# A graph transformer on one core: the hop stage's first two periods as written-out lists, with the MLP's last two down chunks among them

**Profile.** How to read it: one execution, slowest core, us unless ns; L and a number is a source line. 1 busy time by engine, 2 the same in 40 slices (tenths; PEclk the granted TensorE clock), 3 DMA queues, 4 the chain that set the end, 5 groups by cost and what they waited for, 6 DMA issues and landing times. The chain is left out here.

```text
span 1210.7 us, 36979 instructions
## 1 busy us (share of the span) xinstructions
PE 1181.6 (98%) x13418; PEld 1026.5 (85%) x13418; DVE 1001.9 (83%) x3878; ACT 815.8 (67%) x2791; POOL 638.0 (53%) x553
## 2 busy tenths in 40 slices
PE   8999999999999999999999999899999999999986
PEld 8778888787887999999999999688888888888875
DVE  7899989988887767767766774689999999999997
ACT  3799899898986222222222222788998898889984
POOL 6787878878764111211211130457766666667673
PEclk9899999999999999999999999899999999999999
DMA  5110010110001000000000000000100010000001
GB/s 183 50 54 28 28 54 28 47 35 28 28 2 38 8 0 0 0 0 0 0 0 0 0 2 8 10 11 28 37 29 29 28 46 29 29 29 28 29 20 46
DMA packets 15324, 31.79 MB, mean 26 GB/s; under 512 B 1600, under 2 KB 4672, under 8 KB 15168
## 3 DMA queue, kind: packets, MB, share of 16 engines
q1 hardware_dynamic: 12480, 25.96, 6.5%
q10 hardware_dynamic: 2688, 3.81, 0.9%
HBM read 21.38 MB, written 8.39 MB: 25 GB/s over the span
## 5 line engine op out<-in xcount | busy, mean ns | idle before, releaser
L1132 ACT ACTIVATE hid<-bank,b_folded 128x512 f32<-128x512 f32 x128 | 87.9, 689 | 242.0 <-PE bank L186 242.0
L1361 POOL TENSOR_TENSOR h_probs<-h_probs,shares 128x512 f32<-128x512 f32 x128 | 132.6, 1041 | 168.7 <-DVE shares L1864 168.4
L708 ACT ACTIVATE probs<-probs,least 128x128 f32<-128x128 f32 x512 | 198.2, 395 | 14.6 <-DVE least L812 12.3
L1697 ACT ACTIVATE h_probs<-h_probs,h_least 128x128 f32<-128x128 f32 x512 | 198.1, 396 | 4.0 <-DVE h_least L1852 3.7
L397 POOL TENSOR_TENSOR probs<-probs,a_shares 128x512 f32<-128x512 f32 x128 | 131.4, 1040 | 75.5 <-DVE a_shares L839 73.2
L1163 DVE CAST hid_hi<-hid 128x512 fp32r<-128x512 f32 x128 | 84.5, 660 | 75.4 <-ACT hid L1132 71.7
L1097 PE MATMUL bank<-w_hi,hid_hi 128*128 128x256 f32 x512 | 145.7, 285 | 0.0
L1097 PE MATMUL bank<-w_hi,hid_lo 128*128 128x256 f32 x512 | 144.8, 283 | 0.0
L1097 PE MATMUL bank<-w_lo,hid_hi 128*128 128x256 f32 x512 | 144.8, 283 | 0.0
L159 POOL TENSOR_SCALAR var_eps<-moments 128x4 f32<-128x4 f32 x16 | 3.6, 228 | 235.3 <-DVE moments L154 235.3
L1852 DVE CUSTOM_DVE_ANT_0 h_probs<-bank,fill 128x128 f32<-128x128 f32 x512 | 117.5, 285 | 9.8 <-DVE bank L1838 3.5
(11 more groups left out here) (154 smaller groups left out, 3522.8 us busy)
## 6 DMA issues: line engine op xcount, KB each, us to landing
xin<-x_in SPq DMA_DIRECT2D x16, 512.0 KB, 3.7
out<-y SPq DMA_DIRECT2D x31, 256.0 KB, 2.0
adj_sb<-adj_in SPq DMA_DIRECT2D x16, 256.0 KB, 3.9
h_adj_sb<-adj_in SPq DMA_DIRECT2D x16, 256.0 KB, 3.1
acts<-w ACTq DMA_DIRECT2D x2, 1024.0 KB, 12.2
rows<-vec_rows ACTq DMA_DIRECT2D x1, 640.0 KB, 7.6
acts<-wq ACTq DMA_DIRECT2D x1, 256.0 KB, 4.7
acts<-wk ACTq DMA_DIRECT2D x1, 256.0 KB, 5.0
```

The costliest lines, as they stand in the source:

```text
L708: last = nc.scalar.activation(probs[pair][:, j, h, :], probs[pair][:, j, h, :], ACT.Exp, scale=-1.0, bias=least[pair][:, j, h:h + 1], accu ...
L1132: nc.scalar.activation(hid[m % RING][:, :], (bank[m % RING] if of is None else of)[:, :], ACT.Gelu, bias=b1_folded[:, m:m + 1]).then_inc(g ...
L1361: nc.gpsimd.tensor_tensor(part, part, shares[slot % 2][:, :, :].unsqueeze(3) .broadcast_to([128, PAIR, KH, N]), ALU.mult).then_inc(normali ...
L1697: last = nc.scalar.activation(probs[pair][:, j, h, :], probs[pair][:, j, h, :], ACT.Exp, scale=-1.0, bias=least[pair][:, j * H + h:j * H + ...
```

**Starting point.**

| | us |
|---|---|
| median of three runs | 1212.04 |
| the profiled execution, its time | 1212.52 |
| its span in the trace | 1210.7 |
| TensorE (PE) busy | 1181.6 (98%) |
| VectorE (DVE) busy | 1001.9 (83%) |
| ScalarE (ACT) busy | 815.8 (67%) |
| GpSimd (POOL) busy | 638.0 (53%) |

**Computes.**

```python
# layer 0
x1  = x + (softmax(q @ k.T / sqrt(32) + where(adj > 0, 0.1 * adj * adj, -inf)) @ v) @ wo + bo
x2  = x1 + gelu(layernorm(x1) @ w1 + b1) @ w2 + b2          # 256 -> 1024 -> 256
# layer 1
q, k, v = x2 @ Wq.T + bq, x2 @ Wk.T + bk, x2 @ Wv.T + bv
pros = softmax(where(adj == 0, -16384.0, q @ k.T))
z = v
for _ in range(4):
    z = 0.9 * (pros @ z) + 0.1 * v
out = layernorm(x2 + z) * gamma + beta
```

**Patch.** The MLP's last group issues its ups 6 and 7 without downs between them, then the hop stage's first transposes, then downs 4 and 5. Downs 6 and 7 are issued from the hop stage's list. The hop stage's loop starts at t = 2, and periods up to t = 1 are written out for each engine in an order of their own (TensorE's and VectorE's beginnings are shown; ScalarE's and GpSimd's lists are cut). The buffer `h_probs0` moves to another place in SBUF.

```diff
                             up_chunk(g, m)
-                            if m >= 2:
+                            if m >= 2 and (nxt or m < MC - 2):
                                 down_chunk(g, m - 2)
...
-                        for m in (MC - 2, MC - 1):
+                        for m in ((MC - 2, MC - 1) if nxt else (MC - 4, MC - 3)):
                             down_chunk(g, m)
...
                     run(pe, group)
+                    mlp_end["down_chunk"] = down_chunk
...
-                probs = [sb(s, f"h_probs{i}", [128, PAIR, H, N]) for i in range(2)]
+                probs_behind = sb(s, "h_probs1", [128, PAIR, H, N])
+                sb(s, "under_w2", [128, PAIR, H, N])
...
+                probs = [sb(s, "h_probs0", [128, PAIR, H, N]), probs_behind]
...
-                PERIODS = range(-2, GROUPS - 1)
+                PERIODS = range(2, GROUPS - 1)
...
+                    down_chunk = mlp_end["down_chunk"]
+                    project(0, 2)
+                    project(0, 3)
+                    project(0, 4)
+                    project(0, 5)
+                    scores(0, 0)
+                    project(0, 6)
+                    down_chunk(GROUPS - 1, MC - 2)
+                    project(0, 7)
+                    project(1, 0)
+                    project(1, 1)
+                    down_chunk(GROUPS - 1, MC - 1)
+                    scores(0, 1)
+                    project(1, 2)
+                    project(1, 3)
+                    transpose_probs(0, 0)
+                    project(1, 4)
+                    transpose_probs(0, 1)
+                    transpose_probs(0, 2)
+                    project(1, 5)
+                    transpose_probs(0, 3)
+                    project(1, 6)
+                    scores(1, 0)
+                    forward(0, 0, 0)
+                    project(1, 7)
+                    back(0, 0, 0)
...
+                    keep_round(0, 0)
+                    keep_round(0, 1)
+                    mask_round(0, 0)
+                    keep_round(0, 2)
+                    mask_round(0, 1)
+                    values(0, 0)
+                    keep_round(0, 3)
+                    values(0, 1)
+                    mask_round(0, 2)
+                    invert_sums(0, 0)
+                    mask_round(0, 3)
+                    split_low_half(dve, 1, 0, hi_ready, lo_ready)
+                    invert_sums(0, 1)
+                    split_low_half(dve, 1, 1, hi_ready, lo_ready)
...
                     mlp_add_down(dve, GROUPS - 1)
...
```

More of the change, by code:

```diff
@@ L144, in graph_transformer @@
         tr = bank[4:6]
+        mlp_end = {}
         att_end = {}
@@ L1380, in root_one @@
                             .then_inc(one_rstd[j], 1)
+                    mask(0)
+                    mask(1)
+                    normalise_round(0, 0)
+                    normalise_round(0, 1)
+                    normalise_round(0, 2)
+                    normalise_round(0, 3)
+                    normalise_round(0, 4)
+                    normalise_round(0, 5)
+                    z_parts(0)
+                    normalise_round(0, 6)
+                    normalise_round(0, 7)
+                    normalise_round(1, 0)
                     for t in PERIODS:
@@ L1542, in back_one @@
                         transpose.then_inc(one_back[j], 1)
+                    down_chunk = mlp_end["down_chunk"]
[24 more added lines that the diff above has]
+                    back(0, 0, 0)
+                    project(2, 0)
+                    project(2, 1)
+                    transpose_probs(0, 4)
+                    forward(0, 0, 1)
+                    transpose_probs(0, 5)
+                    project(2, 2)
+                    back(0, 0, 1)
+                    transpose_probs(0, 6)
+                    project(2, 3)
+                    transpose_probs(0, 7)
+                    forward(0, 0, 2)
+                    forward(0, 1, 0)
+                    scores(1, 1)
+                    project(2, 4)
+                    back(0, 1, 0)
+                    project(2, 5)
+                    back(0, 0, 2)
+                    transpose_probs(1, 0)
+                    forward(0, 1, 1)
+                    forward(0, 0, 3)
+                    transpose_probs(1, 1)
+                    project(2, 6)
+                    transpose_probs(1, 2)
+                    back(0, 0, 3)
+                    transpose_probs(1, 3)
+                    project(2, 7)
+                    back(0, 1, 1)
+                    scores(2, 0)
+                    forward(1, 0, 0)
+                    forward(0, 1, 2)
                     for t in PERIODS:
@@ L1719, in copy_one @@
                             .then_inc(one_copied[j], 1)
+                    project(0, 2)
+                    project(0, 3)
+                    project(0, 4)
+                    project(0, 5)
+                    exponentials(0, 0)
+                    exponentials(0, 1)
+                    project(1, 0)
+                    project(1, 1)
+                    exponentials(0, 2)
+                    exponentials(0, 3)
+                    project(1, 2)
+                    exponentials(0, 4)
+                    project(1, 3)
+                    copy_probs(0, 0)
+                    exponentials(0, 5)
+                    copy_probs(0, 1)
+                    project(1, 4)
+                    copy_probs(0, 2)
+                    project(1, 5)
+                    copy_probs(0, 3)
+                    exponentials(0, 6)
+                    exponentials(0, 7)
+                    copy_hop(0, 0, 0)
+                    exponentials(1, 0)
+                    project(2, 0)
+                    project(2, 1)
+                    exponentials(1, 1)
+                    copy_hop(0, 0, 1)
+                    copy_probs(0, 4)
+                    copy_probs(0, 5)
+                    exponentials(1, 2)
+                    copy_probs(0, 6)
+                    copy_probs(0, 7)
+                    project(2, 2)
+                    exponentials(1, 3)
+                    project(2, 3)
+                    copy_hop(0, 1, 0)
+                    project(2, 4)
+                    copy_hop(0, 0, 2)
+                    exponentials(1, 4)
+                    exponentials(1, 5)
+                    copy_probs(1, 0)
+                    project(2, 5)
+                    copy_hop(0, 0, 3)
+                    copy_probs(1, 1)
+                    copy_hop(0, 1, 1)
+                    copy_probs(1, 2)
+                    copy_probs(1, 3)
+                    exponentials(1, 6)
+                    exponentials(1, 7)
+                    copy_hop(1, 0, 0)
+                    copy_hop(0, 1, 2)
+                    exponentials(2, 0)
+                    project(3, 0)
+                    project(3, 1)
+                    exponentials(2, 1)
+                    copy_hop(1, 0, 1)
+                    copy_probs(1, 4)
                     for t in PERIODS:
@@ new lines, in _ @@
+                    mask_round(0, 3)
+                    split_low_half(dve, 1, 0, hi_ready, lo_ready)
+                    invert_sums(0, 1)
+                    split_low_half(dve, 1, 1, hi_ready, lo_ready)
+                    invert_sums(0, 2)
+                    keep_round(0, 4)
+                    mask_round(0, 4)
+                    invert_sums(0, 3)
+                    keep_round(0, 5)
+                    keep_round(0, 6)
+                    mask_round(0, 5)
+                    mask_round(0, 6)
@@ new lines, in _ @@
+                    keep_round(0, 7)
+                    invert_sums(0, 4)
+                    mask_round(0, 7)
+                    invert_sums(0, 5)
+                    mlp_add_down(dve, GROUPS - 1)
+                    values(1, 0)
+                    keep_round(1, 0)
+                    invert_sums(0, 6)
+                    mask_round(1, 0)
+                    keep_round(1, 1)
+                    invert_sums(0, 7)
+                    values(1, 1)
+                    take_hop(0, 0, 0)
@@ new lines, in _ @@
+                    mask_round(1, 1)
+                    split_low_half(dve, 2, 0, hi_ready, lo_ready)
+                    split_low_half(dve, 2, 1, hi_ready, lo_ready)
+                    invert_sums(1, 0)
+                    keep_round(1, 2)
+                    invert_sums(1, 1)
+                    mask_round(1, 2)
+                    keep_round(1, 3)
+                    mask_round(1, 3)
+                    take_hop(0, 0, 1)
+                    invert_sums(1, 2)
+                    keep_round(1, 4)
@@ new lines, in _ @@
+                    keep_round(1, 5)
+                    invert_sums(1, 3)
+                    mask_round(1, 4)
+                    take_hop(0, 1, 0)
+                    mask_round(1, 5)
+                    take_hop(0, 0, 2)
+                    invert_sums(1, 4)
+                    keep_round(1, 6)
+                    keep_round(1, 7)
+                    mask_round(1, 6)
+                    mask_round(1, 7)
```

(18 more changed lines are left out.)

**Effect.** Change in run time: -0.66%.

The kernel takes 1204.18 us, the median of five runs (1202.54 to 1207.43), against 1212.66 us before in five runs beside them (1211.72 to 1214.18). The ratio is 0.9934, with a 95% interval from 0.9915 to 0.9953: faster by 8.5 us, between 5.7 and 10.3 us by the interval. The profiled execution took 1202.54 us with a span of 1200.7 us.

The account below looks back on a forecast made before the run. TensorE, waiting for the hop stage's start, was taken as the bound: 4.1 us of waits plus 2.7 us of clock make 6.8 us, less 0.8 us for the handover leaves 6 us, so 1206.0 us, range 1201.5 to 1212.0.

Parts of the forecast that it names:

- TensorE's waits at the join: Where the MLP hands over to the hop stage, TensorE stands still for 3.3, 1.4, 1.1 and 0.8 us, 6.6 us together.
- Two chunks of the MLP fill the waits: Two down chunks, 2.9 us of matmuls, move among the first projections; with waits left, TensorE gains 4.1 us.
- The clock's fall: After the join's first two waits, TensorE's clock falls for two 5 us stretches, costing about 2.7 us more.
- About 2.5 us of waits stay: At the join, VectorE's new order empties the value banks later, so about 2.5 of 6.6 us of waits remain.
- 0.8 us are taken off for the handover to the loop: Where the written-out periods pass to the hop stage's loop, 0.8 us of the 6.8 us gain is deducted.
- The strongest way to the other side: After the join, VectorE, over 90% busy, is the true bound; gain swallowed, time near 1214 us; no separate chance given.

**Why the prediction was right.**

The cause of the gain is shown: TensorE no longer stands still where the MLP hands over to the hop stage. Its named waits there fall from 6.6 to 1.6 us, and its clock, which fell to a granted mean of 0.63 and 0.69 in two stretches of 5 us, stays at 1.00. From the MLP's first up chunk to the first store of the output the trace is 8.0 us shorter, 5.2 us of them time in which TensorE stood still and 2.8 us time in which it was busy; the medians of the whole kernel differ by 8.5 us (1212.66 to 1204.18). The forecast was 1206.0 us, 6 us below the 1212.04 us known of before.

- **TensorE's waits at the join set the time.** Right, though one reading was off: of the 3.3 us that the forecast put down to group 1's transposes 2.4 us stand there, and 0.9 us stand 23 us later, between the two sets of transposes of group 2. From the first store to the last it takes 384.9 us before and after, so all that was won at the join reached the end.
- **Two chunks of the MLP fill the waits.** Right, but the new order of the lists takes as much of the waits away by itself. With the chunks alone moved and the old lists kept, the waits were 3.4 us and the kernel took 1207.19 us (beside 1212.48 us for the kernel before). With the lists alone, the chunks back at the MLP's end, the waits were 3.4 us too, and the kernel took 1209.57 us. Each took 3.2 us of waits away, both together 5.0 us.
- **The clock's fall costs 2.7 us beyond the waits.** Right, and it measured 2.5 us: with transposes of no use put into the two waits of the old kernel around group 1's second transposes (2.4 and 1.4 us), the clock stayed at 1.00 and the stretch from the first up to the first store was 2.5 us shorter. Only, the clock did not fall behind both waits, as the forecast has it, but between them, at 766.3 us; its taking off 1.5 us for low clock inside the waits fits that. The moved chunks save that cost; the lists alone do not, since with them the clock still fell to 0.50 in one stretch of 5 us. This is why the chunks alone gain 5.4 us of that stretch and the lists alone 3.3 us.
- **About 2.5 us of waits stay.** Mis-sized: 1.6 us stayed. VectorE does empty the second value bank later, as forecast, if one counts from the first scores: group 1's second transposes started 5.6 us after them before (760.12 to 765.74) and start 6.8 us after them now (754.62 to 761.45). But a value chunk and a down chunk, 1.4 us each, have come into this time, and TensorE waits only 0.6 us. The next waits, for the low split and for masked scores, vanish behind the other chunk and the second score pair. The largest that is left, 0.8 us for the keys' copy, was not in the count by name.
- **0.8 us are taken off for the handover to the loop.** This step failed: nothing was lost there. In the kernel after, the last hop matmuls of the written-out list end at 802.8 us, and TensorE is busy without a gap from 770 to 820 us.
- **The strongest way to the other side, VectorE as the true bound that swallows the gain,** did not occur. VectorE's busy share after the join is as high as before (19.3 of 20 us between 840 and 860 us, 19.4 before), and yet the first and the last store come earlier by the same 10.0 us, 2.0 us of which arise in attention ahead of the change.

The forecast of 6 us was 4.1 us of waits, 2.7 us of clock and 0.8 us off; the trace shows 5.2 us of standing still, of which 5.0 us are named waits, and 2.8 us less of busy time, of which the filled waits account for 2.5 us: 8.0 us. So the errors did not cancel, they lie on one side, and the 2.0 us by which the gain was put too low are the waits (1.1 us), the handover (0.8 us) and the clock (0.1 us). The buffer's new place in SBUF was not tried by itself, but with it and the lists alone the stretch shrank by 3.3 us for 3.2 us of waits, so little room is left for an effect of its own.

**What to carry to other kernels.**

Where one stage hands over to the next, the last independent work of the old stage can be worth more between the first steps of the new one than ahead of them: here 2.9 us of matmuls, only moved, took 3.2 us of waits and a fall of the clock away. Price a wait of TensorE with the clock in the stretch behind it: here the clock fell behind a wait of 2.4 us, and the fall cost 2.5 us more than the waits themselves. Whether a gain at a join reaches the end is seen by comparing the first and the last store of both traces. And divide the stretch that got shorter into standing still and busy: here 5.2 and 2.8 us, beside 5.0 us of named waits and 2.5 us that filling the waits showed for the clock.

**What was not expected of the hardware.**

The clock fell without any long pause. In the kernel with the lists alone it fell at about 764.7 us (granted 0.66 from 764.5 to 765.0 us and 0.50 behind), with waits of 0.8 us (to 757.9 us), 1.4 us (to 763.5 us) and 0.6 us (to 764.7 us) ahead of it, and another of 0.6 us came after the fall; the granted clock was 0.50 in the stretch from 765 to 770 us. In the kernel before, the one wait behind which it fell was 2.4 us. With the chunks alone, waits of 0.95, 0.36 and 0.93 us, 4 to 8 us apart, left it at 1.00. The rows show the level by the step of like matmuls (timeline of the kernel with the lists alone, group 1's query projections):

```profile
769.40 0.63 PE L227 MATMUL bank<-xnT_lo,wq_hi 128*128 128x512 f32 x1
769.83 0.63 PE L227 MATMUL bank<-xnT_hi,wq_hi 128*128 128x512 f32 x1
770.26 0.63 PE L227 MATMUL bank<-xnT_hi,wq_lo 128*128 128x512 f32 x1
...
771.52 0.40 PE L227 MATMUL bank<-xnT_hi,wq_lo 128*128 128x512 f32 x1
771.76 0.39 PE L227 MATMUL bank<-xnT_lo,wq_hi 128*128 128x512 f32 x1
```

The step is 0.43 us at the lower of the two levels (1.2 GHz) and 0.24 us at the upper (2.4 GHz). The Trainium skill (TensorE: Matmul & The Clock Gate, Part 1) says that the gate knows only these two levels and that idling brings the lower one; the two steps here agree with that, and a granted mean of 0.63 or 0.85 is then a stretch with some of either.

The part of the span ahead of the first up chunk was 363.1 and 363.5 us in the two traces with written-out lists and 364.8 to 365.1 us in the three without, though the instructions there are the same. TensorE stands still for 6.5 us of it in the kernel before and for 4.0 us in the kernel after. Five traces don't tell chance from a cause, and no run was made for it.
